# Attention tile and router of a small vision-transformer block: half the mixing products, stacked high and low parts, first loads in three pieces, new hand-written orders

## Chip, cores, metric

One core of a Trainium2 chip runs the whole kernel. The metric is the device time of one execution in microseconds (us). TensorE is called PE, VectorE DVE, ScalarE ACT, GpSimd POOL and SyncE SP; the profile does the same.

## The reference, cut to what matters

64 images of 64x64 pixels become 16 tokens each, 1,024 tokens of 256 features, in eight tiles of 128 tokens (eight images). One block follows: attention with 16 heads of 16 features, within an image, and a mixture of 8 experts, all of them computed for every token, of which 4 count.

```python
h = patches @ W.T + b + pos_emb
a = layernorm(h)
q, k, v = split(a @ w_in.T)
num = exp(rope(q) @ rope(k).T / 4)                  # 16 heads, 16 keys per image
den = sum(exp(q @ k.T / 4))
y = (num / den) @ v @ w_out.T
h = h + layernorm(y + a) * gamma + beta
x = layernorm(h)
logits = x @ router_weight.T + router_bias
combine = softmax over the 4 greatest logits, 0 elsewhere
gate, up = split(x @ gate_up_proj[e].T + gate_up_bias[e])
act = (clip(up, -7, 7) + 1) * min(gate, 7) * sigmoid(1.702 * min(gate, 7))
out = h + sum_e combine[e] * (act @ down_proj[e].T + down_bias[e])
```

## The kernel before

Each engine runs a list of named jobs in the order in which it is written out in `tensor_order`, `vector_order`, `scalar_order` and `pool_order`. An engine never passes a job that waits. The jobs of the attention part, for tile t of 128 tokens:

- `tok` t: PE multiplies six 128-wide chunks of patches by `wtok`, in float32 (two passes, so 12 matmul records). DVE adds the position row and takes the statistics, POOL takes the root and writes the normalised tile `x1`.
- `x1T` t: PE transposes `x1`; ACT writes the high part `xh` (F32R, a reduced float32), DVE the rest `xl`. A product is then made of three F32R matmuls (high by high, high by low, low by high), in `split_product` (L428 to L430).
- `q`, `k` for half and chunk: PE multiplies; DVE turns them (shuffle, times cosine, times sine: L846, L847, L849), POOL adds and zeroes the rows of the other head (`qz`) or adds (`kr`). ACT keeps the plain ones.
- `v` t: ACT copies it into `vz` twice, the even heads into one array, the odd ones into another, whose other places are zero (a memset of POOL at the start).
- `scores` t: 4 bf16 matmuls lay a mask, then 64 float32 matmuls of 32x32 by 64 columns (128 records). ACT takes the exponential into `e_sb`.
- `den` t: DVE sums, inverts and spreads the denominators. `rT` t: PE transposes them (L592), ACT copies them to `rden_t` (L684).
- `mix` t: 64 float32 matmuls of 32x32 by 32 columns (128 records, L583): for each of 16 places one with the even heads of `vz` and one with the odd, summed in PSUM. DVE multiplies the sum by `rden_t` into `yt` (L863) and signals `y_ready`, on which the next `scores` of PE waits, since it writes the same banks, and `proj` t, since it reads `yt`.
- `proj` t, `norm2` t, `x2T` t: the output product, both layer norms (DVE and POOL), and the second transpose.

The router (`logits`, `lgT`, `compare`, `equal`, `rank`, `router`, `pick`) makes the weights of half a batch (four tiles) at a time. `cTf` transposes them and `downb` multiplies them by the experts' down biases in float32. The experts run in 64 steps: `ga` p and `up` p are six F32R matmuls of 512 columns each, DVE's `g`, `u` and `m`, ACT's `sil` and `ah` and POOL's `al` make the activation in two parts, and `dn` is twelve F32R matmuls of 256 columns. `split` makes the two parts of an expert's weights, on ACT and POOL. Steps 0 to 16 are woven by hand between the attention jobs; from step 17 on the order is regular.

PSUM: four banks in turn for small jobs; `scores` holds another four, shared by `scores`, `mix` and `rT`, and later by the experts. SP issues all loads, the patches of tile 0 and `wtok` in two halves first.

## Time and profile before

| | |
|---|---|
| median of 3 runs (lowest to highest) | 392.21 us (391.07 to 396.57) |
| the profiled execution: device time | 396.21 us |
| its span in the trace | 394.4 us, so 1.8 us lie around it |
| mean granted clock of TensorE | 0.968 of full speed |
| PE busy | 369.0 us (94% of the span) |
| DVE, ACT, POOL busy | 243.4, 145.5, 209.9 us |

The times below are microseconds from the start of the span. A matmul record of the profile has a modelled end, so what one costs is read from the distance between two starts, not from its duration.

### The profile page before, as it was taken

The page shows a single profiled execution, that of the slowest core. Times are in us where ns is not written, and L with a number is a line of the kernel's source. Part 1 is how long each engine was busy: PE and PEld are TensorE (multiplying, and loading weights), DVE is VectorE, ACT ScalarE, POOL GpSimd, SP SyncE. Part 2 cuts the span into 40 slices and gives each one's busy share as a digit, 9 for nine tenths or more (in the row PEclk, how much of TensorE's full clock was granted, in tenths as well). Part 3 has the DMA queues.
Part 4 walks back from the last instruction along what each step waited for, and adds up shares of the span by engine and source line. Part 5 has one row for each costly group of instructions (what it writes and reads, how often), then busy time and mean ns, then how long its engine had stood idle before and what let it go on. Part 6 is the DMA issues. An engine that isn't in the chain of part 4 may idle for free.

```text
span 394.4 us, 9473 instructions
## 1 busy us (share of the span) xinstructions
PE 369.0 (94%) x3932; PEld 315.5 (80%) x3932; DVE 243.4 (62%) x470; ACT 145.5 (37%) x255; POOL 209.9 (53%) x196
## 2 busy tenths in 40 slices
PE   4998697689988999999999999999999999999996
PEld 3887576567766888888988888888988888888885
DVE  0568457865978586586566554655647557465564
ACT  1115314325556341633343433423424423433221
POOL 2578534956774173544666356546545654662321
PEclk9999969959988999999999999999999999999999
DMA  7830100113210006020122201202310000000011
GB/s 233 312 118 31 57 3 3 30 32 83 84 57 2 3 0 215 16 65 27 43 67 54 55 28 55 70 10 55 79 29 1 2 0 2 0 2 0 1 51 58
DMA packets 10863, 20.04 MB, mean 51 GB/s; under 512 B 1338, under 2 KB 3140, under 8 KB 10820
## 3 DMA queue, kind: packets, MB, share of 16 engines
q1 hardware_dynamic: 10820, 19.43, 15.9%
q8 instruction: 31, 0.51, 0.5%
q14 instruction: 12, 0.10, 0.1%
HBM read 18.38 MB, written 1.05 MB: 49 GB/s over the span
## 4 chain that ended last, share of the span: by engine, by line
PE 84%; DVE 5%; POOL 3%; issue 3%; ACT 2%; DMA 1%; DVEq 0%; SPq 0%; ACTq 0%
PE bank L428 10%; PE bank L429 9%; PE bank L430 9%; PE scores L428 6%; PE scores L429 6%; PE scores L430 6%; PE bank L508 5%; PE bank L461 5%; PE bank L463 5%; PE bank L462 5%; PE scores L462 3%; PE scores L461 3%; PE scores L463 3%; PE scores L568 3%; PE scores L583 2%
## 5 line engine op out<-in xcount | busy, mean ns | idle before, releaser
L787 POOL TENSOR_TENSOR halves<-first,halves 128x512 fp32r<-128x512 f32 x63 | 83.1, 1320 | 122.5 <-ACT halves L716 108.7
L710 ACT ACTIVATE first<-first 128x512 f32<-128x512 f32 x64 | 40.5, 633 | 133.9 <-DVE first L941 133.8
L428 PE MATMUL bank<-xh,whi 128*128 128x512 f32 x160 | 64.4, 403 | 0.1
L941 DVE TENSOR_SCALAR first<-bank,bias 128x512 f32<-128x512 f32 x40 | 30.0, 749 | 55.4 <-PE bank L430 55.4
L429 PE MATMUL bank<-xl,whi 128*128 128x512 f32 x160 | 63.2, 395 | 0.0
L777 POOL TENSOR_TENSOR wlo<-raw,whi 128x512 fp32r<-128x512 f32 x48 | 62.8, 1313 | 0.0
L430 PE MATMUL bank<-xh,wlo 128*128 128x512 f32 x160 | 62.8, 392 | 0.0
L954 DVE SCALAR_TENSOR_TENSOR first<-first 128x512 f32<-128x512 f32 x64 | 48.7, 761 | 2.4 <-POOL halves L787 2.3
L716 ACT CAST halves<-first 128x512 fp32r<-128x512 f32 x64 | 39.6, 619 | 26.0 <-PE bank L463 16.3
L461 PE MATMUL bank<-whi,halves 128*128 128x256 f32 x152 | 43.7, 287 | 0.3 <-POOL halves L787 0.3
L462 PE MATMUL bank<-wlo,halves 128*128 128x256 f32 x152 | 43.4, 286 | 0.0
L463 PE MATMUL bank<-whi,halves 128*128 128x256 f32 x152 | 43.4, 286 | 0.0
L730 POOL TENSOR_TENSOR rstd<-ve,power 128x1 f32<-128x1 f32 x24 | 16.1, 670 | 43.1 <-DVE ve L804 43.0
L428 PE MATMUL scores<-xh,whi 128*128 128x512 f32 x96 | 37.7, 392 | 0.0
L429 PE MATMUL scores<-xl,whi 128*128 128x512 f32 x96 | 37.6, 392 | 0.0
L430 PE MATMUL scores<-xh,wlo 128*128 128x512 f32 x96 | 37.3, 389 | 0.0
L941 DVE TENSOR_SCALAR first<-scores,bias 128x512 f32<-128x512 f32 x24 | 18.0, 751 | 30.5 <-PE scores L430 30.5
L428 PEld LDWEIGHTS bank<-xh,whi 128*128 128x128 f32 x160 | 30.5, 191 | 6.5 <-issue 0.8
L430 PEld LDWEIGHTS bank<-xh,wlo 128*128 128x128 f32 x160 | 30.3, 190 | 6.7
L429 PEld LDWEIGHTS bank<-xl,whi 128*128 128x128 f32 x160 | 30.5, 190 | 4.9
L946 DVE TENSOR_SCALAR first<-bank,bias 128x512 f32<-128x512 f32 x40 | 29.9, 748 | 4.5 <-PE bank L430 4.3
L461 PEld LDWEIGHTS bank<-whi,halves 128*128 128x128 f32 x152 | 29.4, 194 | 2.6 <-issue 0.5
(147 smaller groups left out, 728.5 us busy)
## 6 DMA issues: line engine op xcount, KB each, us to landing
raw<-in_wffn SPq DMA_DIRECT2D x40, 256.0 KB, 2.7
raw<-in_x SPq DMA_DIRECT2D x8, 384.0 KB, 5.0
raw<-in_wffn SPq DMA_DIRECT2D x8, 260.0 KB, 2.7
out<-h SPq DMA_DIRECT2D x8, 128.0 KB, 1.8
second<-in_wtok SPq DMA_DIRECT2D x2, 384.0 KB, 4.8
raw<-in_wqkv SPq DMA_DIRECT2D x1, 768.0 KB, 7.8
wo<-in_wo SPq DMA_DIRECT2D x1, 256.0 KB
pos<-in_pos SPq DMA_DIRECT2D x1, 128.0 KB, 6.2
```

Source lines behind the costliest of these rows:

```text
L428: nc.tensor.matmul(dst, wh, xhi, start=first, stop=False)
L429: nc.tensor.matmul(dst, wh, xlo, start=False, stop=False)
L430: return nc.tensor.matmul(dst, wl, xhi, start=False, stop=last)
L461: nc.tensor.matmul(y, ah[:, m, cols], high, start=m == 0, stop=False)
L462: nc.tensor.matmul(y, ah[:, m, cols], low, start=False, stop=False)
L463: return nc.tensor.matmul(y, al[:, m, cols], high, start=False, stop=m == IC - 1)
L710: nc.scalar.activation(swish[:, at % 2], gate[:, at % 2], ACT.Silu, scale=ALPHA)\
L716: nc.scalar.copy(ah[:, at % 4], act[:, at % 2]).then_inc(ah_ready, 1)
L777: nc.gpsimd.tensor_tensor(wlo[e % 2][:, cols], source_of(e, k), whi[e % 2][:, cols].bitcast(F32), ALU.subtract).then_inc(wlo_ready, 1)
L787: nc.gpsimd.tensor_tensor(al[:, at % 4], act[:, at % 2], ah[:, at % 4].bitcast(F32), ALU.subtract).then_inc(al_ready, 1)
L941: nc.vector.tensor_scalar(gate[:, at % 2], gate_ps[buffer_of(at)], bias[e % 2][:, at % IC:at % IC + 1], LIMIT, ALU.add, ALU.min).then_inc( ...
L954: nc.vector.scalar_tensor_tensor(out=act[:, at % 2], in0=up[:, at % 2], scalar=1.0 - LIMIT, in1=swish[:, at % 2], op0=ALU.max, op1=ALU.mul ...
```

## The change

1. **Mix.** `vz` goes; ACT copies `v` once, whole, into `v_sb`. `mix` makes 32 float32 matmuls of 32x32 by 64 columns: each head's values by the exponentials of both heads of the pair. ACT copies the turned denominators twice, once times the even mask and once times the odd one. DVE multiplies 128x512 numbers instead of 128x256 (now signalling `mix_read`, on which PE's next `scores` waits), and a second DVE instruction adds the two halves into `yt` and signals `y_ready`.
2. **Router and down biases.** The router's weights stand in one F32R operand twice, high part in rows 0 and low part from row 32 on, so `logits` takes four F32R matmuls, not six; `lgT` transposes 64 rows instead of 8; DVE adds the two parts. `cTf` transposes 96 columns (weights high, high, low), `bdown` has 96 rows, and `downb` is one F32R matmul per tile in place of one in float32. DVE's `pick` has two more small instructions and `lgT` one; POOL's `rwl` becomes a DVE instruction, with one more on `bdown_r`; ACT has a copy of `bdown`. `bdown` is loaded as 96 KB, not 8 KB.
3. **First loads.** Patches of tile 0 and `wtok` come in three pairs of 128 KB and 256 KB, and PE's `tok` 0 waits for one pair before each two chunks. SP issues six loads where it issued three.
4. **Orders.** All four lists are new up to about step 16.

```diff
 def tensor_order():
+        ("tok", 0), ("tok", 1), ("tok", 2), ("x1T", 0), ("tok", 3), ("x1T", 1), ("tok", 4), ("x1T", 2), ("x1T", 3),
+        ("q", (0, 0)), ("k", (0, 0)), ("tok", 5), ("q", (0, 1)), ("v", 0), ("k", (0, 1)), ("v", 1), ("v", 2),
+        ("tok", 6), ("v", 3), ("x1T", 4), ("scores", 0), ("tok", 7), ("v", 4), ("mix", 0), ("rT", 0), ("x1T", 5),
+        ("scores", 1), ("x1T", 6), ("mix", 1), ("x1T", 7), ("rT", 1), ("proj", 0), ("v", 5), ("scores", 2),
+        ("q", (1, 0)), ("k", (1, 0)), ("proj", 1), ("mix", 2), ("v", 6), ("rT", 2), ("q", (1, 1)), ("scores", 3),
+        ("k", (1, 1)), ("mix", 3), ("rT", 3), ("v", 7), ("proj", 2), ("x2T", 0), ("proj", 3), ("scores", 4),
+        ("x2T", 1), ("mix", 4), ("x2T", 2), ("rT", 4), ("proj", 4), ("x2T", 3), ("scores", 5), ("ga", 0),
+        ("logits", 0), ("up", 0), ("lgT", 0), ("ga", 1), ("mix", 5), ("rT", 5), ("up", 1), ("ga", 2), ("x2T", 4),
+        ("proj", 5), ("up", 2), ("scores", 6), ("ga", 3), ("mix", 6), ("rT", 6), ("up", 3), ("ga", 4), ("x2T", 5),
+        ("proj", 6), ("up", 4), ("scores", 7), ("ga", 5), ("dn", (0, 0)), ("dn", (0, 1)), ("mix", 7), ("rT", 7),
+        ("dn", (0, 2)), ("up", 5), ("proj", 7), ("cTf", 0), ("dn", (0, 3)), ("ga", 6), ("up", 6), ("ga", 7),
+        ("x2T", 6), ("x2T", 7), ("up", 7), ("ga", 8), ("up", 8), ("ga", 9), ("logits", 1), ("up", 9), ("ga", 10),
...
 def vector_order():
+        ("tok", 0), ("tok", 1), ("tok", 2), ("tok", 3), ("wsplit", 0), ("x1T", 0), ("wsplit", 1), ("x1T", 1),
+        ("x1T", 2), ("x1T", 3), ("tok", 4), ("q", (0, 0)), ("k", (0, 0)), ("tok", 5), ("q", (0, 1)), ("k", (0, 1)),
+        ("tok", 6), ("x1T", 4), ("den", 0), ("tok", 7), ("mix", 0), ("den", 1), ("x1T", 5), ("x1T", 6), ("x1T", 7),
+        ("mix", 1), ("proj", 0), ("norm2", 0), ("den", 2), ("q", (1, 0)), ("proj", 1), ("mix", 2), ("k", (1, 0)),
+        ("norm2", 1), ("den", 3), ("q", (1, 1)), ("k", (1, 1)), ("mix", 3), ("proj", 2), ("x2T", 0), ("norm2", 2),
+        ("proj", 3), ("den", 4), ("norm2", 3), ("mix", 4), ("x2T", 1), ("rw", 0), ("x2T", 2), ("x2T", 3), ("proj", 4),
...
 def pool_order():
+        ("tok", 0), ("tok", 1), ("tok", 2), ("beta", 0), ("tok", 3), ("q", (0, 0)), ("tok", 4), ("k", (0, 0)),
+        ("q", (0, 1)), ("k", (0, 1)), ("beta", 1), ("tok", 5), ("tok", 6), ("beta", 2), ("tok", 7), ("proj", 0),
+        ("split", (0, 0)), ("beta", 3), ("split", (0, 1)), ("split", (0, 2)), ("proj", 1), ("q", (1, 0)), ("beta", 4),
+        ("norm2", 0), ("k", (1, 0)), ("norm2", 1), ("q", (1, 1)), ("k", (1, 1)), ("proj", 2), ("norm2", 2),
+        ("proj", 3), ("split", (0, 3)), ("split", (0, 4)), ("split", (0, 5)), ("norm2", 3), ("split", (1, 0)),
...
 # SP
-            sp.dma_start(patches[:, 0], A_x[0]).then_inc(patch_in[0], 16)
-            for c in range(DK):
-                sp.dma_start(wtok[:, c], A_wtok[:, c * FK // DK:(c + 1) * FK // DK]).then_inc(wtok_in[c], 16)
+            for c in range(FK // 2):
+                two = slice(c * 2 * P, (c + 1) * 2 * P)
+                sp.dma_start(raw[0][:, two], A_x[0, :, two]).then_inc(first_in[c], 16)
+                sp.dma_start(wtok[:, 2 * c:2 * c + 2], A_wtok[:, 2 * c:2 * c + 2]).then_inc(first_in[c], 16)
...
 # PE, tok
-                        if at == 0 and k % (FK // DK) == 0:
-                            pe.wait_ge(wtok_in[k // (FK // DK)], 16)
+                        if at == 0 and k % 2 == 0:
+                            pe.wait_ge(first_in[k // 2], 32)
...
 # PE, scores
-                        pe.wait_ge(y_ready, at)
+                        pe.wait_ge(mix_read, at)
...
 # PE, mix
-                        for y in range(2):
-                            for i in range(4):
-                                d = c * P + 32 * i
-                                for j in range(4):
-                                    rows = slice(32 * j, 32 * j + 32)
-                                    col = c * 64 + y * 32
-                                    last = nc.tensor.matmul(scores[32 * i:32 * i + 32, j, 256 + c * 32:288 + c * 32],
-                                                            vz[rows, at % TPH, y, d:d + 32],
-                                                            e_sb[rows, i, 0, col:col + 32],
-                                                            start=(y == 0), stop=(y == 1))
+                        for i in range(4):
+                            d = c * P + 32 * i
+                            for j in range(4):
+                                rows = slice(32 * j, 32 * j + 32)
+                                last = nc.tensor.matmul(scores[32 * i:32 * i + 32, j, 256 + c * 64:320 + c * 64],
+                                                        v_sb[rows, at % TPH, d:d + 32],
+                                                        e_sb[rows, i, 0, c * 64:c * 64 + 64], start=True, stop=True)
...
 # PE, logits
-                        last = split_product(bank(job), rwh[:, k], rwl[:, k], xh[:, k, cols], xl[:, k, cols],
-                                             k == 0, k == DK - 1)
+                        nc.tensor.matmul(bank(job), rwh[:, k], xh[:, k, cols], start=k == 0, stop=False)
+                        last = nc.tensor.matmul(bank(job), rwh[:, k], xl[:, k, cols], start=False, stop=k == DK - 1)
...
 # ACT, v and rT
-                    for y in range(2):
-                        own = [a.rearrange("p (g y n) -> p g y n", y=2, n=DH)[:, :, y]
-                               for a in (vz[:, at % TPH, y], bank(job)[:, 0:D])]
-                        last = nc.scalar.copy(*own)
-                    last.then_inc(freed(job), 1)
+                    nc.scalar.copy(v_sb[:, at % TPH], bank(job)[:, 0:D]).then_inc(freed(job), 1)
...
-                    nc.scalar.copy(rden_t[:], scores[:, 0:DK, 384:512]).then_inc(rden_t_ready, 1)
+                    turned = scores[:, 0:DK, 384:512].rearrange("p c (j q) -> p c j q", q=32)
+                    for y, own in ((0, even), (1, odd)):
+                        last = nc.scalar.activation(rden_t[:, :, :, y].rearrange("p j c q -> p c j q"), turned, ACT.Copy,
+                                                    scale=own)
+                    last.then_inc(rden_t_ready, 1)
...
 # DVE, mix
-                                            ALU.mult).then_inc(y_ready, 1)
+                    nc.vector.tensor_tensor(mixed_sb[:].rearrange("p j c y q -> p j (c y q)"), scores[:, :, 256:384],
+                                            rden_t[:].rearrange("p j c y q -> p j (c y q)"), ALU.mult)\
+                        .then_inc(mix_read, 1)
+                    dve.wait_ge(mix_read, at + 1)
+                    nc.vector.tensor_tensor(yt[:, at % 2].rearrange("p c (j q) -> p j c q", q=32), mixed_sb[:, :, :, 0],
+                                            mixed_sb[:, :, :, 1], ALU.add).then_inc(y_ready, 1)
```

## Rows read from the trace of the kernel before

**Rows 1.** The page, part 1: busy time, share of the span, instructions.

```profile
PE 369.0 (94%) x3932; PEld 315.5 (80%) x3932; DVE 243.4 (62%) x470; ACT 145.5 (37%) x255; POOL 209.9 (53%) x196
```

**Rows 2.** Busy time in stretches: span, PE, PEld, DVE, ACT, POOL, granted clock, DMA, GB/s.

```profile
48.70:55.50 6.80, 6.80 (x141) 4.81 (x142) 4.56 (x14) 1.02 (x1) 2.25 (x4) 0.50 0.01 2
55.50:79.40 23.90, 17.85 (x698) 13.85 (x696) 17.48 (x43) 8.55 (x19) 15.44 (x17) 1.00 0.06 15
79.40:89.70 10.30, 8.82 (x274) 6.87 (x275) 5.81 (x16) 3.12 (x8) 6.79 (x8) 0.50 0.12 30
...
143.30:185.40 42.10, 41.72 (x229) 34.93 (x229) 28.83 (x49) 15.84 (x26) 20.70 (x17) 1.00 0.22 70
```

**Rows 3.** The chain that ended last, parts of 40 to 83: start, us, what it was.

```profile
40.53 1.24 POOL kr L757
...
42.01 0.59 PE scores L559 x4
...
74.53 1.44 DVE h L879
...
82.92 0.96 PE scores L559 x4
```

**Rows 4.** PE in order of time: start, us, what; `mix` 5 and two of `downb`.

```profile
101.37 1.29 PE L583 MATMUL scores<-e_sb,vz 32*32 32x32 f32 x128
102.58 0.44 PE L592 MATMUL scores<-const,rden_d 128*128 128x128 f32 x2
...
183.41 1.99 PE L629 MATMUL scores<-bdown,x 8*128 8x256 f32 x8
185.41 0.47 PE L428 MATMUL bank<-xh,whi 128*128 128x512 f32 x1
```

**Rows 5.** PE in order of time: the 64-column matmuls of `scores` 5, and `lgT`.

```profile
93.96 0.80 PE L568 MATMUL scores<-second,kr 32*32 32x64 f32 x60
...
95.36 0.41 PE L616 MATMUL bank<-const,x 8*128 8x8 f32 x4
```

**Rows 6.** PE in order of time: `q` of half 0 starts; F32R matmuls, 512 and 256 columns.

```profile
27.16 0.59 PE L428 MATMUL bank<-xh,halves 128*128 128x512 f32 x1
...
28.51 0.40 PE L430 MATMUL bank<-xh,halves 128*128 128x512 f32 x1
28.74 0.28 PE L428 MATMUL bank<-halves,xh 128*128 128x256 f32 x1
28.86 0.27 PE L429 MATMUL bank<-halves,xh 128*128 128x256 f32 x1
```

**Rows 7.** Groups on DVE, ACT and POOL, 0 to 190: busy, mean ns | idle before.

```profile
L847 DVE TENSOR_TENSOR ropec<-bank,const 128x512 f32<-128x512 f32 x8 | 5.4, 673 | 0.0
...
L863 DVE TENSOR_TENSOR yt<-scores,rden_t 128x256 f32<-128x256 f32 x8 | 3.4, 423 | 8.8 <-ACT rden_t L684 8.7
...
L684 ACT COPY rden_t<-scores 128x256 f32<-128x256 f32 x8 | 3.0, 371 | 12.8 <-PE scores L592 12.8
...
L733 POOL TENSOR_SCALAR x<-h,mv,rstd 128x256 f32<-128x256 f32 x16 | 20.2, 1260 | 1.7
```

**Rows 8.** PE in order of time: `mix` 3, cut in two.

```profile
74.95 1.00 PE L583 MATMUL scores<-e_sb,vz 32*32 32x32 f32 x94 [1.11 <-ACT e_sb L680]
77.02 0.43 PE L583 MATMUL scores<-e_sb,vz 32*32 32x32 f32 x34 [1.07 <-issue]
```

**Rows 9.** The page, part 3: queues, packets, MB, share of 16 engines.

```profile
q8 instruction: 31, 0.51, 0.5%
```

**Rows 10.** All engines in order of time, 0 to 11: the first loads and the first tile.

```profile
1.16 0.89 SPq L376 DMA_DIRECT2D second<-in_wtok  x2
...
5.19 10.95 PE L508 MATMUL bank<-second,raw 128*128 128x256 f32 x36 [5.19 <-DMA second<-in_wtok]
```

**Rows 11.** As rows 2, for the first tiles.

```profile
5.20:11.10 5.90, 5.90 (x14) 4.73 (x15) 0.76 (x2) 0.00 (x0) 0.00 (x0) 1.00 0.82 303
11.10:16.00 4.90, 4.90 (x24) 4.26 (x24) 2.04 (x8) 0.83 (x1) 2.73 (x4) 1.00 1.01 378
```

More of the change, by code:

```diff
@@ L230, in build @@
         rwh = sb("rwh", [P, DK, P], F32R)
-        rwl = sb("rwl", [P, DK, P], F32R)
-        bdown = sb("bdown", [EXPERTS, D])
+        bdown = sb("bdown", [3 * 32, D])
+        bdown_r = sb("bdown_r", [3 * 32, D], F32R)
         wo = sb("wo", [P, DK, D])
@@ L285, in build @@
         comb = sb("comb", [P, NT, EXPERTS])
-        flat_x1 = x1[0:EXPERTS].rearrange("p t n -> p (t n)")
-        cTf = [flat_x1[:, 0:HALF], flat_x1[:, 3 * HALF:4 * HALF]]
-        lgT = [flat_x1[:, HALF:2 * HALF], flat_x1[:, 2 * HALF:3 * HALF]]
+        comb_r = sb("comb_r", [P, NT, 3, 32], F32R)
+        flat_x1 = x1[:].rearrange("p t n -> p (t n)")
+        cTf = [sb(f"cTf{i}", [3 * 32, HALF], F32R) for i in range(2)]
+        lgT = [flat_x1[0:2 * 32, HALF:2 * HALF], flat_x1[0:2 * 32, 2 * HALF:3 * HALF]]
         const_in, rows_in, wqkv_in, small_in = (sem(n) for n in ("const_in", "rows_in", "wqkv_in", "small_in"))
         apart_in = sem("apart_in")
-        wtok_in = [sem(f"wtok_in{c}") for c in range(DK)]
+        first_in = [sem(f"first_in{c}") for c in range(FK // 2)]
         patch_in = [sem(f"patch_in{i}") for i in range(4)]
@@ L417, in claim @@
                     pe.wait_ge(exped, count_before("scores", job))
-                    pe.wait_ge(y_ready, count_before("mix", job))
+                    pe.wait_ge(mix_read, count_before("mix", job))
             def quiet(job, count):
@@ L448, in gate_up @@
                     pe.wait_ge(free[RING + src], total[RING + src])
-                    pe.wait_ge(y_ready, NT)
+                    pe.wait_ge(mix_read, NT)
                 for c in range(DK):
@@ L468, in room_for @@
                     pe.wait_ge(free[RING + i], total[RING + i])
-                    pe.wait_ge(y_ready, NT)
+                    pe.wait_ge(mix_read, NT)
                 elif n < 2:
@@ L615, in _ @@
                     for i in range(TPH):
-                        last = nc.tensor.transpose(bank(job)[:, i * EXPERTS:(i + 1) * EXPERTS],
-                                                   lgT[at][:, i * P:(i + 1) * P], ident[0:EXPERTS, 0:EXPERTS])
+                        last = nc.tensor.transpose(bank(job)[:, i * 64:(i + 1) * 64], lgT[at][:, i * P:(i + 1) * P],
+                                                   ident[0:64, 0:64])
                     last.then_inc(ready, 1)
@@ L621, in _ @@
                     for i in range(TPH):
-                        last = nc.tensor.transpose(bank(job)[0:EXPERTS, i * P:(i + 1) * P],
-                                                   comb[:, at * TPH + i], ident)
+                        parts = comb_r[:, at * TPH + i].rearrange("p s e -> p (s e)").bitcast(F32)
+                        last = nc.tensor.transpose(bank(job)[0:3 * 32, i * P:(i + 1) * P], parts, ident)
                     last.then_inc(ready, 1)
@@ L628, in _ @@
                         cols = slice((at % 2 * 2 + i) * P, (at % 2 * 2 + i + 1) * P)
-                        last = nc.tensor.matmul(bank(job)[:, i * D:(i + 1) * D], cTf[at // 2][:, cols], bdown[:],
+                        last = nc.tensor.matmul(bank(job)[:, i * D:(i + 1) * D], cTf[at // 2][:, cols], bdown_r[:],
                                                 start=True, stop=True)
@@ L697, in _ @@
                     arrived(act_eng, job)
-                    nc.scalar.copy(lgT[at], bank(job)[0:EXPERTS, :]).then_inc(freed(job), 1)
+                    nc.scalar.copy(lgT[at], bank(job)[0:2 * 32, :]).then_inc(freed(job), 1)
                 elif kind == "router":
@@ L704, in _ @@
                     arrived(act_eng, job)
-                    nc.scalar.copy(cTf[at], bank(job)[0:EXPERTS, :]).then_inc(freed(job), 1)
+                    nc.scalar.copy(cTf[at][:], bank(job)[0:3 * 32, :]).then_inc(freed(job), 1)
                 elif kind == "sil":
@@ L1007 @@
     rw = np.zeros((P, DK, P), np.float32)
-    rw[:, :, 0:EXPERTS] = rows(np.asarray(L0_ffn_router_weight).T, DK)
+    bdown = np.zeros((3 * 32, D), np.float32)
+    for part in range(2):
+        rw[:, :, part * 32:part * 32 + EXPERTS] = rows(np.asarray(L0_ffn_router_weight).T, DK)
+    for part in range(3):
+        bdown[part * 32:part * 32 + EXPERTS] = np.asarray(L0_ffn_down_proj_bias)
     arrays = {
```

90 lines of the change are left out of this document (41 added, 49 removed), and 49 rows, old and new, of the table order.

## The prediction

> **What bounds the kernel now.** I read the share of busy time first, then the same by stretches, then the chain that ended last, then single jobs of PE in order of time. PE is busy 94% of the span, the next engine 62% [rows 1]; the reader should see there that PE has some 25 us left to lose outside its work. By stretches they lie early: between 55.5 and 79.4 PE is busy for 17.9 of 23.9 us, between 143.3 and 185.4 for 41.7 of 42.1 [rows 2], and after 185.4 the regular expert steps run back to back. So in the last two thirds only fewer or shorter PE instructions help; in the first third the order and the chains between the engines count as well.
>
> A second loss is PE's clock. Between 48.7 and 55.5 and between 79.4 and 89.7 the granted clock is 0.50 [rows 2], so 1.2 GHz and not 2.4. The first shown follows a time in which PE ran small matmuls and waited for the attention chain, the second a stretch in which it was idle for a quarter. The mean clock of 0.968 over 394.4 us makes 2 x 0.032 x 394.4 = 25 us of half clock, in four such stretches (two are shown). PE was nearly always busy in them, so they cost up to half of it, some 11 us. The first tile is at that level too, although the column shows 1.00: 14 records in 5.9 us are 0.42 us each, then 24 in 4.9 us 0.20 [rows 11].
>
> The chain that ended last shows what held PE early [rows 3]: `scores` 0 starts at 42.0, right behind POOL's last `kr`, and `scores` 4 at 82.9, behind a row of DVE and POOL steps and `proj` 3. The orders, not PE's work, place these two starts.
>
> **Part 1, mix.** `mix` 5 issues 128 records in 102.58 - 101.37 = 1.21 us, 9.5 ns each [rows 4]. The new one has 64 records, of 64 columns. `scores` 5 has such: 128 records from 93.96 to 95.36, 10.9 ns each [rows 5]. That gives 64 x 10.9 = 0.70 us, and by 9.5 ns 0.61. I take 0.70, since the shape is the same: a gain of 0.51 us, 4.1 us for eight (4.8 by the other end).
>
> The Trainium skill (TensorE: Matmul & The Clock Gate, Part 1, on issue floors) says that starts of matmuls never come closer than about 25 ns however small they are. By that rule a mix would take 64 x 25 = 1.6 us before and 0.8 after, a gain of 6.4 us for eight. The row of `mix` 5 disagrees: its 64 matmuls, two records each, took 1.21 us, 19 ns a matmul.
>
> Against this stands a longer chain. DVE multiplies 128x512 from PSUM (0.67 us by L847) where it multiplied 128x256 (0.42), and adds 128x256 more, 0.42 by the same row, with a wait between, 0.07 [rows 7]: 0.25 us until `mix_read`, 0.74 until `y_ready`. ACT makes two copies of 0.37 [rows 7] for one: 0.37 more. So the next `scores` may start 0.62 - 0.51 = 0.1 us later than before if it has nothing else to wait for, and `proj` 0.6 later. Eight times that is 1 us and 5 us if all is on the path; nothing, where filler jobs cover it. DVE has 8 x 0.74 = 6 us more work in a part where it is busy for 17.5 of 23.9 us [rows 2]. ACT's `v` copy gets a little shorter, POOL's first memset is off the path; both at nothing, with PE waiting for DMA or other engines then.
>
> The change also thins PE's instruction stream. 3932 matmuls and as many weight loads [rows 1] over 31 packets of 0.51 MB in queue q8 [rows 9] are 254 records a packet: q8 brings PE's instructions, and one `mix` eats a whole packet in 1.2 us. `mix` 3 was cut in two by a stop of 1.07 us that waited for nothing visible [rows 8]; four such stops within jobs cost about 4.8 us. With half the instructions some of them should go; I count half, 2.4 us, between 0 and 4.8.
>
> The Trainium skill (Runtime: NRT & Kernel Launch, Instruction fetch mechanics) says that instructions come in blocks of 16 KiB, 256 of them, and that the fetch is mostly hidden. The packet size agrees with the 254 records above. By its second half the stops have another cause and stay, which takes the 2.4 us away again.
>
> **Part 2, router and biases.** `downb`: eight records in 2.0 us, 0.25 each [rows 4]; 16 in all, 4.0 us. Eight F32R matmuls of 256 columns at 0.12 [rows 6] are 0.95. Gain 3.0 us, in the PE-bound part, so the whole counts. `logits`: four F32R matmuls of 512 columns fewer at 0.23 [rows 6], 0.9 us; half of it in the PE-bound part. `lgT` moves 64 columns where it moved 8; 8 x 0.05 = 0.4 at most, 0.1 taken. DVE's three to five small instructions more per half batch cost under 1 us each time (the dearest like the 0.42 row) and stand in `pick`, `lgT`, on which only `cTf`, `take` and the router wait: nothing, as PE has 8 expert steps queued. If DVE is late there, they cost up to 1.5. ACT's extra `bdown_r` copy, at most 0.37, sits ahead of `scores` 0, at about 37, and waits for a load that SP issues in the first dozen microseconds: nothing. Sum of part 2: 3.6 us.
>
> **Part 3, first loads.** PE starts at 5.19, when 768 KB are in, at some 300 GB/s [rows 10, 11]. With 384 KB it starts about 384 KB / 0.30 = 1.3 us earlier, minus part of an issue more. SP needs 0.89 us for two loads [rows 10], so the three additional issues delay all later loads by 1.3 us: the second patches (needed when tile 0 ends, 5 us after PE's start) and the position rows. At half clock a chunk pair takes 4 x 0.42 = 1.7 us, longer than its 384 KB. I take 1.1 us of gain; between 0 (the later loads decide) and 2.5 (the clock rises earlier too).
>
> **Part 4, orders.** PE does the same jobs; what can go is idle time and half clock. I walked through the new order by hand with the durations above (a `tok` 12 x 0.22 = 2.6 us, a `q` or `k` 6 x 0.23, `scores` 1.9 with its mask, exponential and the like about 1.0, a POOL pass 1.26 [rows 7], `kr` 1.24 [rows 3]), letting each job wait for its inputs and its engine.
> - Before, `q` of half 0 starts at 27.16 [rows 6], after seven `tok`. Now it stands behind five: 27.2 - 5.2 - 1.1 = 20.9; but `x1T` 3 has to come through DVE, POOL, ACT and DVE again, so 22.5. The turning of q and k on DVE and POOL takes the 14.9 us again (27.16 to 42.01), so `scores` 0 is at 37, 5 us earlier, with one `tok` (2.6) left to do behind it.
> - `scores` 4 comes at 73.5 in place of 82.9. What is late there is POOL: two `norm2` lie ahead of the last q and k.
> - `up` 7 ends at 127.9 in place of 143.3 [rows 2], 15.4 us earlier, with DVE and PE close to each other all the way.
>
> The walk holds parts 1 and 3 and half of `logits`, but no half clock and no stop. Before had 11 us and 4.8 us of these. PE is idle less in the walk, but not full, so half clock will come again; I put back half of each, 5.5 + 2.4, less a tenth that hides in waits, 7 us: 15.4 - 7 = 8.4. Ends: nothing put back, 15.4, and all of it put back, 0. Behind 143.3, `downb` and the second `logits` give 3.0 + 0.5, with 0.2 for `lgT` and a late transpose taken off: 3.3.
>
> **Sum.** 8.4 + 3.3 = 11.7 us. The profiled execution takes 394.4 + 1.8 = 396.2, so its like would be 384.5. The median of the runs is 392.2, 4 us under the profiled one, whose clock may have been worse than usual; the difference goes from the median: **380.5 us**.
>
> **Rivals.**
> - A, the walk is right in full: little half clock, no stops. 392.2 - 18.7 = 373.5. For it: fewer instructions and less idle time. Against: PE still waits once or twice per tile.
> - B, the early part is bound by DVE and POOL, not by the order: what is taken from PE's mix turns into waits for the longer DVE step, and only part 2 and the first loads remain: 3.3 + 1.1 = 4.4, so 388. For it: DVE's 17.5 of 23.9 us and 6 us more work; the 8.8 us that DVE waited for `rden_t` [rows 7] show that this chain is at times the bound.
> - C, slower: the mix chain decides for every tile. If no filler stands between `mix` and `proj` and `proj` and the norms feed what PE does next, 8 x (0.74 + 0.37) = 8.9 us are added and PE, with a third fewer small matmuls, is idle longer, so that half clock holds through the attention part: of the 85 us from 42 to 127, 18 more PE us at half clock cost 9. 392.2 + 8.9 + 9 - 4.4 - 4.1 = 401.5. It decides from the point where PE idles longer between `scores` 0 and `up` 7 than it did before. For it: the second half-clock stretch came behind such waits [rows 2, 3]. Against: there are jobs between in the new order.
> - D, the count of matmuls decides and not their columns: a new mix takes 32 x 19 ns = 0.61 us by [rows 4], 0.1 us less each, 0.7 in the sum: 379.8, inside the forecast. A fixed floor for each matmul is the rule of the Trainium skill's page on TensorE named above; by its 25 ns a mix would take 0.8 us, and the sum would be 381.3.
>
> **Chances.** Forecast 0.55 (376 to 385), A 0.17, B 0.20, C 0.06, D 0.02. The range 373 to 389 leaves out C and what lies beyond A and B, together less than 2 in 10. Faster by over 2% (under 384.4; two per cent is about what a measurement of this kernel can tell from no change) are the forecast but for its upper edge, A and D: 0.73; within 2%, B and that edge: 0.21; slower by over 2%, C: 0.06.
>
> **What would show it.** In the changed trace: `mix` of 64 records in 0.65 to 0.75 us at full clock; `downb` records 0.12 us apart; L847-like 0.67 us for the first DVE step of `mix`; PE's start at 4.1; `scores` 0 near 37, `scores` 4 near 74, `up` 7 ending before 137; fewer stops without a releaser; half clock in the sum under 20 us. The prediction is wrong if `scores` 4 does not come at least 5 us earlier, if PE waits for `yt` or `rden_t` longer than before in most tiles, or if half clock grows.

## The result and the profile after

**The change makes the kernel faster by 0.8%, not by 3%.** Over 20 runs of each, the changed kernel has a median of 391.72 us (389.32 to 393.63) and the one before 394.91 (391.07 to 397.18): a ratio of 0.992 [0.990, 0.994]. Ratios, here and below, leave out a kernel's slow runs, those more than 1.5% above its fastest, while the medians are over all runs. The forecast was 380.5 us, with a range of 373 to 389; the median lies above it. The profiled execution after took 389.32 us (span 387.5), the lowest of its 20, and the one before 396.21 (span 394.4), above its median. So 6.9 us between the two traces stand for about 3.2 between the medians, and I read the traces for where time lies, not for how much the change is worth.

The page after, parts 1 and 3, answers to [rows 1, 9]:

```profile
PE 362.9 (94%) x3408; PEld 307.9 (79%) x3408; DVE 249.1 (64%) x486; ACT 146.6 (38%) x254; POOL 210.1 (54%) x195
...
q8 instruction: 27, 0.44, 0.5%
```

PE has 6.1 us less to do, DVE 5.7 more. The parts themselves did nearly what was forecast. PE in order of time, `mix` 5, `lgT` and a `downb` pair [rows 4, 5]:

```profile
99.16 0.46 PE L616 MATMUL scores<-const,x 64*128 64x64 f32 x4
...
101.14 0.85 PE L584 MATMUL scores<-e_sb,v_sb 32*32 32x64 f32 x64
101.93 0.44 PE L592 MATMUL scores<-const,rden_d 128*128 128x128 f32 x2
...
160.77 0.64 PE L629 MATMUL scores<-bdown_r,cTf 96*128 96x256 f32 x4
161.25 0.39 PE L430 MATMUL bank<-xh,whi 128*128 128x512 f32 x1
```

From one start to the next, `mix` takes 0.79 us where it took 1.21, and the four records of two `downb` take 0.48, 0.12 each, where eight took 2.0.

What did not come is the early part. The same stretches as in [rows 2], then the second stretch at half clock, `scores` 0 to `up` 7 as a whole, and the tail:

```profile
48.70:55.50 6.80, 6.31 (x204) 5.09 (x186) 3.19 (x8) 3.03 (x7) 0.00 (x0) 0.50 0.01 2
...
55.50:79.40 23.90, 19.30 (x453) 14.84 (x452) 22.63 (x50) 10.57 (x20) 19.65 (x21) 0.93 0.14 35
...
79.50:96.60 17.10, 13.58 (x346) 9.44 (x345) 12.57 (x34) 4.31 (x8) 13.84 (x16) 0.50 0.25 65
...
40.00:140.00 100.00, 87.88 (x1853) 67.73 (x1852) 79.62 (x184) 43.01 (x75) 61.80 (x65) 0.86 0.12 34
...
139.90:182.00 42.10, 41.23 (x244) 35.91 (x244) 30.24 (x55) 19.22 (x33) 23.91 (x20) 1.00 0.24 75
```

The reader should see DVE in the second row: busy for 22.6 of 23.9 us, where it was 17.5 before [rows 2]. PE still idles there for 4.6 us. Then comes a stretch of 17.1 us at 0.50 in place of 10.3. The mean clock is 0.964, so half clock is 2 x 0.036 x 387.5 = 28 us in the sum, 3 more than before. From 40 to 140 DVE is busy for 79.6 us, 10 more than in the same stretch of the trace before:

```profile
40.00:140.00 100.00, 85.11 (x2343) 67.46 (x2342) 69.54 (x166) 41.36 (x73) 58.41 (x63) 0.88 0.12 35
```

The chain that ended last, parts of 39 to 80 [rows 3]:

```profile
39.61 0.59 PE scores L562 x4
...
57.85 1.62 DVE h L877
...
65.00 0.70 DVE mixed_sb L859
...
71.09 0.26 DVE rden L850
71.45 1.21 issue
...
76.45 0.61 DVE mixed_sb L859
77.09 0.88 DVE yt L863
...
79.33 0.92 PE scores L562 x4
```

From 54.6 to 79.3 this chain lies almost wholly on DVE; the 1.21 us of "issue" at 71.45 lie inside a DVE copy of 1.34 us, shown below. `scores` 4 starts at 79.3 (before 82.9), and `up` 7 ends at 139.9 (before 143.3). From there to the end it is 247.6 us against 251.1: 3.5 us, as forecast. The early part gave 3.4 us in these two traces, where 8.4 were forecast.

Three DVE instructions of that chain are far longer than others of their own kind. All engines in order of time, after; the rows of DVE and of POOL:

```profile
55.33 0.42 DVE L863 TENSOR_TENSOR yt<-mixed_sb 128x256 f32<-128x256 f32 x1
...
57.85 1.61 DVE L877 SCALAR_TENSOR_TENSOR h<-z,rstd,h 128x256 f32<-128x256 f32 x1 [0.51 <-DVE z L872]
57.90 1.28 POOL L773 TENSOR_TENSOR wlo<-raw,whi 128x512 fp32r<-128x512 f32 x1
...
65.34 1.26 POOL L751 TENSOR_TENSOR ropec<-ropec,ropes 128x512 f32<-128x512 f32 x1
65.72 1.17 DVE L863 TENSOR_TENSOR yt<-mixed_sb 128x256 f32<-128x256 f32 x1
...
71.32 1.26 POOL L756 TENSOR_TENSOR kr<-ropec,ropes 128x512 f32<-128x512 f32 x1
71.38 1.34 DVE L852 COPY rden_d<-rden 128x256 f32<-128x256 f32 x1
```

With POOL idle at 55.33 (its passes there end at 47.7 and start again at 57.0) the new second step of `mix` takes 0.42 us. At 65.72, beside a POOL pass that ends at 66.60, the same instruction takes 1.17 and ends at 66.89. The other two end 0.28 and 0.14 us after the POOL pass beside them. `h` is recorded 0.05 us ahead of its POOL pass, so the trace does not show there which came first. Groups on DVE and ACT, 0 to 190, after [rows 7]:

```profile
L877 DVE SCALAR_TENSOR_TENSOR h<-z,rstd,h 128x256 f32<-128x256 f32 x8 | 7.9, 986 | 1.5 <-DVE z L872 1.5
...
L863 DVE TENSOR_TENSOR yt<-mixed_sb 128x256 f32<-128x256 f32 x8 | 5.5, 694 | 0.3
L859 DVE TENSOR_TENSOR mixed_sb<-scores,rden_t 128x512 f32<-128x512 f32 x8 | 5.5, 688 | 3.5 <-ACT rden_t L680 3.5
...
L680 ACT ACTIVATE rden_t<-scores,const 128x256 f32<-128x256 f32 x16 | 6.7, 470 | 15.1 <-PE scores L592 15.0
```

The Trainium skill (SBUF — State Buffer, Who interferes with whom) has a rule for this: a DVE instruction with two inputs in SBUF and a GpSimd instruction that reads SBUF take turns for one port pair, and the one that comes second waits for all of the other; with one input in PSUM DVE is not held. This trace agrees for `yt`: its three long ones, 0.87, 1.17 and 1.39 us, each start while a POOL pass runs, and the other five took 0.42 to 0.43 (one of them starts in the last 0.1 us of a pass). `yt` was 0.42 us before, with `scores` in PSUM as one input (mean 423 [rows 7]); now both are in SBUF, and it has a mean of 694 ns and a maximum of 1390.

### The profile page after: what moved, and what is told of

Its sections match the earlier page's. It is cut to its first block, busy times and chain, and to the rows that moved or that the text cites. A ratio compares the mean times of both kernels' runs of the same rounds, so it can differ in the third digit from the quotient of the medians.

```text
span 387.5 us, 8448 instructions
## 1 busy us (share of the span) xinstructions
PE 362.9 (94%) x3408; PEld 307.9 (79%) x3408; DVE 249.1 (64%) x486; ACT 146.6 (38%) x254; POOL 210.1 (54%) x195
## 4 chain that ended last, share of the span: by engine, by line
PE 76%; DVE 9%; POOL 4%; issue 3%; SPq 2%; ACT 2%; DMA 2%; DVEq 0%; ACTq 0%
PE bank L430 9%; PE bank L431 9%; PE bank L432 9%; PE scores L430 6%; PE scores L431 6%; PE scores L432 6%; PE bank L463 5%; PE bank L465 5%; PE bank L464 5%; PE scores L464 3%; PE scores L463 3%; PE scores L465 3%; PE scores L571 3%; DMA raw<-in_x 2%; PE bank L511 1%
## 5 line engine op out<-in xcount | busy, mean ns | idle before, releaser
L962 DVE SCALAR_TENSOR_TENSOR first<-first 128x512 f32<-128x512 f32 x64 | 46.2, 721 | 1.4 <-DVE first L954 0.5
L463 PE MATMUL bank<-whi,halves 128*128 128x256 f32 x152 | 43.2, 284 | 0.5 <-POOL halves L783 0.5
L465 PE MATMUL bank<-whi,halves 128*128 128x256 f32 x152 | 43.0, 283 | 0.0
```

The lines of the kernel that those rows point to most:

```text
L463: nc.tensor.matmul(y, ah[:, m, cols], high, start=m == 0, stop=False)
L465: return nc.tensor.matmul(y, al[:, m, cols], high, start=False, stop=m == IC - 1)
L962: nc.vector.scalar_tensor_tensor(out=act[:, at % 2], in0=up[:, at % 2], scalar=1.0 - LIMIT, in1=swish[:, at % 2], op0=ALU.max, op1=ALU.mul ...
```

## The experiments

All ratios are to the kernel before, timed on the same chip beside the kernel in question. "Clock" is the median granted clock over a kernel's timed runs; the kernel before has 0.968 to 0.970. E8, E11, E16 and E18 leave out the odd heads' part of the sum or its denominators, so they give another result and serve to time a step only.

| kernel | ratio [95%] | median us | clock |
|---|---|---|---|
| the change | 0.992 [0.990, 0.994] | 391.7 | 0.960 |
| E1 new orders alone | 0.998 [0.995, 1.001] | 394.2 | 0.964 |
| E2 all but the orders | 1.022 [1.017, 1.028] | 404.5 | 0.960 |
| E3 mix alone | 1.016 [1.011, 1.021] | 401.4 | 0.962 |
| E4 router and biases alone | 1.004 [1.000, 1.007] | 396.9 | 0.968 |
| E5 first loads alone | 1.001 [0.997, 1.004] | 397.1 | 0.968 |
| E6 change, old loads | 0.989 [0.985, 0.994] | 391.8 | 0.958 |
| E7 change, old mix | 0.994 [0.990, 0.998] | 393.4 | 0.963 |
| E8 change, short DVE and ACT steps | 0.989 [0.984, 0.994] | 391.3 | 0.961 |
| E9 change, 40 unused matmuls | 0.994 [0.991, 0.997] | 392.7 | 0.984 |
| E10 before, 29 unused | 0.989 [0.984, 0.994] | 392.6 | 0.988 |
| E11 = E8 with E9's 40 | 0.979 [0.976, 0.982] | 386.2 | 0.991 |
| E12 = E7 with E9's 40 | 0.989 [0.986, 0.993] | 390.8 | 0.996 |
| E13 change, 33 unused | 0.994 [0.991, 0.996] | 392.4 | 0.986 |
| E14 other join, 33 unused | 0.992 [0.989, 0.995] | 392.8 | 0.983 |
| E15 other join | 0.989 [0.985, 0.993] | 390.7 | 0.956 |
| E16 change, short ACT step, 33 | 0.991 [0.988, 0.994] | 392.5 | 0.982 |
| E17 old mix, old loads, 40 | 0.989 [0.983, 0.994] | 391.6 | 0.996 |
| E18 change, short DVE step, 40 | 0.983 [0.979, 0.987] | 389.0 | 0.991 |

**E1 to E5: the parts alone.** Each puts one part of the change, or all but one, on the kernel before. E1 takes the five order functions (and, as these orders ask, moves the low half of the router weights from POOL to DVE); E2 takes the rest. E3, E4 and E5 are the parts of that rest:

```diff
# E1
-        ("tok", 0), ("tok", 1), ("tok", 2), ("x1T", 0), ("tok", 3), ("tok", 4), ("tok", 5), ("x1T", 1), ("x1T", 2),
+        ("tok", 0), ("tok", 1), ("tok", 2), ("x1T", 0), ("tok", 3), ("x1T", 1), ("tok", 4), ("x1T", 2), ("x1T", 3),
...
# E2 = E3 + E4 + E5. E3
+                    nc.vector.tensor_tensor(mixed_sb[:].rearrange("p j c y q -> p j (c y q)"), scores[:, :, 256:384],
...
# E4
-                                                   lgT[at][:, i * P:(i + 1) * P], ident[0:EXPERTS, 0:EXPERTS])
...
+                        last = nc.tensor.matmul(bank(job)[:, i * D:(i + 1) * D], cTf[at // 2][:, cols], bdown_r[:],
...
# E5
-            sp.dma_start(patches[:, 0], A_x[0]).then_inc(patch_in[0], 16)
+                sp.dma_start(raw[0][:, two], A_x[0, :, two]).then_inc(first_in[c], 16)
```

> The kernel before with the four new orders alone (the mix, the router, the down biases and the first loads as before; the router weights' low part is made on DVE in one instruction, where the new order has it). Theory 1, the longer steps of DVE and ACT for the mix eat the gain that the orders bring: then the orders alone gain more than the whole change, ratio 0.975 to 0.99 to before (385 to 391). Theory 2, the new orders themselves are no better than the old ones while DVE and POOL are the bound of the attention part: ratio 0.997 to 1.01. Both: the first scores start by 40.

> The change with the old orders: new mix, new router and biases, first loads in three pieces (DVE's step on the router weights stands behind mix 4). Theory 1: the router, the biases and the first loads give 3.5 to 4.5, the mix costs 0 to 5, so a ratio of 0.99 to 1.003. Theory 2: all of the work taken from PE is kept, 3.5 + 4.1 + 1.1 = 8.7 us, a ratio near 0.978.

> The kernel before with the new mix alone, old orders. Theory 1: no gain or a loss, ratio 1.00 to 1.015, PE waiting longer for yt and for the product. Theory 2: the 0.5 us of each mix are gained, ratio 0.985 to 0.993.

> The kernel before with the stacked router and down biases alone, old orders. Both theories: 3.0 us from the down biases and 0.5 to 0.9 from the logits, ratio 0.990 to 0.993. If the attention part absorbs nothing of it and DVE's additional small steps cost, 0.995.

> The kernel before with the first loads in three pairs alone. The prediction's step: PE starts 1.1 us earlier and keeps it, ratio 0.997. Theory 3, the three additional issues put off the next patches by as much, so that PE waits at tiles 1 to 4 instead: ratio 1.00 to 1.01, PE starting near 4.1 and the first q no earlier than 27.

Neither half of the change helps by itself: the orders give 0.2%, with an interval that holds no change, and the parts cost 2.2%. The parts add up (1.6 + 0.4 + 0.1 = 2.1%), the two halves do not: 2.2 - 0.2 = 2.0% slower would be their sum, and together they are 0.8% faster. So 2.8%, 11 us, lie in how orders and durations fit each other. No expectation had this: E2 and E4 came out slower than all that was named for them (up to 1.003 and 0.995). Why `mix` costs 1.6% in the old orders is seen in what PE waits for in E3, 40 to 140 (total us, times, longest), beside the same of the kernel before and of the change. The profiled execution of E3 took 405.11 us, above its median, so its waits may be somewhat longer than usual:

```profile
PE bank L597 <- DVE yt L862: 9.0, 5, 2.4
PE scores L590 <- DVE rden_d L851: 3.2, 2, 2.9
PE scores L597 <- DVE yt L862: 2.2, 2, 1.3
```

Before:

```profile
PE bank L599 <- DVE yt L863: 3.9, 4, 1.6
PE scores L583 <- issue: 2.7, 3, 1.3
PE scores L559 <- issue: 1.8, 1, 1.8
```

The change:

```profile
PE bank L599 <- DVE yt L863: 4.3, 2, 2.7
PE scores L562 <- DVE mixed_sb L859: 2.0, 2, 1.5
...
PE scores L571 <- issue: 0.8, 2, 0.5
```

In the old orders the longer step goes straight into PE's waits for `yt`, 11.2 us in place of 3.9. This is rival C's mechanism: 1.6% is 6.4 us net of what PE saves, where C's figures make it 8.9 - 4.1 = 4.8 without its half clock and 13.8 with it. The new orders bring the waits for `yt` back to about what they were (4.5 us in all). The same rows show that the stops without a releaser shrank: inside `scores` and `mix`, from the 4.5 us shown and one more of 1.2 to 1.6 (0.8, 0.5 and 0.3). Other traces part the two causes of this. All such stops of PE from 40 to 140 come to 6.6 us before, 4.0 in E1 (orders alone) and 3.8 in E3 (`mix` alone). With the orders and fillers the same, E12 with the old mix has 6.2 and E9 with the new one 2.4.

E4 also tells that the 3 us of `downb` are not PE's alone to give. Behind `up` 7 its trace has 251.7 us, as much as before, although a `downb` there has two records in place of four. What PE waits for in E4, 137 to 200:

```profile
PE bank L429 <- DVE first L956: 2.0, 2, 1.4
PE bank L462 <- POOL halves L787: 0.8, 1, 0.8
PE scores L624 <- DVE comb_r L924: 0.7, 1, 0.7
PE scores L617 <- ACT x L700: 0.5, 1, 0.5
```

Before, this list held 0.3 us in all. With the new orders the 3.5 us stay (E7's tail is 247.6 us too), and the orders without the edit do not give them (E1's tail is 251.1).

The first loads give nothing that shows, in E5 as in E6 below. PE in order of time in the change, with the wait ahead of a row in brackets, and DVE's first instruction:

```profile
4.11 7.63 PE L511 MATMUL bank<-second,raw 128*128 128x256 f32 x24 [4.11 <-DMA second<-in_wtok]
12.20 2.86 PE L511 MATMUL bank<-second,raw 128*128 128x256 f32 x12 [0.46 <-DMA raw<-in_x]
...
19.68 1.53 PE L511 MATMUL bank<-second,raw 128*128 128x256 f32 x6 [1.45 <-DMA raw<-in_x]
...
10.78 0.43 DVE L813 TENSOR_TENSOR pos<-pos,tokb 128x256 f32<-128x256 f32 x1 [10.78 <-DMA tokb<-in_tokb]
```

PE starts 1.08 us earlier, as forecast, and gives 1.9 us back to patches that come late; the position rows are in at 10.8 in place of 9.5.

**E6 to E8: the change less one thing.** E6 has the old loads, E7 the old mix. E8 keeps the new matmuls but makes the steps behind them as short as before:

```diff
-                    for y, own in ((0, even), (1, odd)):
-                        last = nc.scalar.activation(rden_t[:, :, :, y].rearrange("p j c q -> p c j q"), turned, ACT.Copy,
-                                                    scale=own)
+                    nc.scalar.copy(rden_t[:, :, :, 0].rearrange("p j c q -> p c j q"), turned).then_inc(rden_t_ready, 1)
...
+                    own = scores[:, :, 256:384].rearrange("p j (c y q) -> p j c y q", c=DK, y=2)[:, :, :, 0]
+                    nc.vector.tensor_tensor(yt[:, at % 2].rearrange("p c (j q) -> p j c q", q=32), own,
+                                            rden_t[:, :, :, 0], ALU.mult).then_inc(y_ready, 1)
```

> The whole change but for the first loads, which are as before. The prediction's step: 1.1 us slower than the whole change, ratio 0.995 to before. Theory 3: as fast or faster, 0.985 to 0.992, with no wait of PE for patches at tiles 1 to 4.

> The whole change but for the mix, which is as before (new orders, router and biases, first loads). Theory 1, the longer steps of DVE and ACT cost more than PE gains, in the new orders too: faster than the whole change, ratio 0.98 to 0.99 to before. Theory 4, the new orders hide the longer steps: slower than the whole change by the PE time of 4 us, ratio 1.00.

> The whole change, but the mix's steps behind PE are as short as before: ACT copies the turned denominators once and DVE multiplies 128x256 in one instruction, so the odd heads' part of the sum is left out. PE's work is that of the change. It gives the price of the longer steps. Theory 1: 5 us or more below the whole change, ratio near 0.978. Theory 4 (hidden): within 2 us of it, 0.987 to 0.992.

All three lie level with the change within the intervals. Taken by itself, E8 would say that the longer steps cost 0.3%, with anything from nothing to some 0.8% possible. But its trace shows another cover in their place. The chain of E8 ahead of `scores` 4:

```profile
66.88 0.72 POOL rstd L726
67.60 1.25 POOL ropec L748
...
73.47 1.25 POOL kr L753
...
79.04 0.82 POOL second L750
79.87 1.24 POOL kr L753
...
81.34 1.00 PE scores L562 x4
```

Now POOL is the bound from 66.9 to 81.1, and a half-clock stretch of 20.5 us follows from 78.1. PE idles, the clock falls, and what the shorter steps gave seems to be lost to both; the next four kernels test it.

**E9 to E12: hold the clock.** If half clock hides the cost, the test is to hold the clock by other means. These kernels put matmuls of 512 columns on data at hand, whose result nothing reads, at seven places where PE waits in the change (six in E10, on the kernel before):

```diff
+            fillers = {('scores', 1): (('x1T', 6), 6), ('mix', 1): (('x1T', 7), 3), ('scores', 3): (('k', (1, 1)), 3), ('rT', 3): (('v', 7), 7), ('proj', 3): (('proj', 3), 7), ('mix', 4): (('x2T', 2), 3), ('proj', 4): (('proj', 4), 11)}
...
+                if job in fillers:
+                    into, count = fillers[job]
+                    if before[into]:
+                        pe.wait_ge(freed(into), before[into])
+                    for _ in range(count):
+                        nc.tensor.matmul(bank(into), wqh[:, 0, 0:P], wqh[:, 0, P:P + 512], start=True, stop=True)
```

> The whole change, with 40 F32R matmuls of 512 columns added (9.2 us of PE time at full clock) whose results nothing uses, put where PE waits for another engine: 6 ahead of scores 1, 3 ahead of mix 1, 3 ahead of scores 3, 7 ahead of rT 3, 7 ahead of proj 3, 3 ahead of mix 4, 11 ahead of proj 4. Theory 5, the gain went into half clock that PE's idle time brings (17 us of it at 79 to 97): half clock falls from 27 to 31 us to under 15 and the time by 4 to 8 us, ratio 0.972 to 0.982 to before. Theory 6, the clock is not what holds the attention part: the added work costs nothing or up to 4 us, ratio 0.99 to 1.00.

> The kernel before, with 29 such unused matmuls (6.7 us of PE time) where its PE waits: ahead of scores 0, proj 0, mix 3, rT 3, proj 3 and proj 4. Theory 5: mean clock over 0.98, ratio 0.985 to 0.992. Theory 6: 1.00 to 1.01.

> The whole change with both: the mix's short steps (the odd heads' part left out) and the 40 unused matmuls. If the longer steps were hidden by half clock alone, it is 4 us or more below the filled change; if POOL's steps take their place it is within 1.5 us of it.

> The change without the new mix, with the 40 unused matmuls. With the clock held, the new mix is worth its 4.1 us of PE time only where PE is the bound: theory 1 says that this kernel is as fast as the filled change or faster; if the mix is worth its PE time it is 3 to 4 us slower.

One row each for 40 to 140 (columns as in [rows 2]), to be read beside the change's row above. E9:

```profile
40.00:140.00 100.00, 89.19 (x1876) 68.04 (x1875) 79.38 (x178) 41.24 (x71) 57.72 (x63) 0.95 0.12 34
```

E11:

```profile
40.00:140.00 100.00, 92.97 (x1898) 72.48 (x1896) 74.81 (x176) 39.47 (x67) 62.07 (x65) 0.95 0.12 35
```

E12:

```profile
40.00:140.00 100.00, 91.59 (x2403) 72.87 (x2402) 73.56 (x175) 39.59 (x71) 60.57 (x64) 1.00 0.13 35
```

By their median clocks, half clock is 2 x 0.040 x 390 = 31 us in the change and 12.5 us in E9, as it was meant to be, and still E9 is not faster (4 to 8 us were expected if the clock alone hid the gain). Four cells, from the ratios, with E8 timed on another chip than E9 and E11: with its long steps the change stands at 0.992 as it is and at 0.994 with the clock held; with short steps at 0.989 and at 0.979. The short steps alone give 0.3%, the held clock alone nothing; both together give 1.3%, 5 us. DVE's chain and the clock stand side by side as bounds, and each hides the other. With the clock held, the longer steps cost 0.994 - 0.979 = 1.5%, 5.8 us. E12 fits this: the old mix has the short steps but gives back PE's 8 x 0.42 = 3.4 us, so it should be some 5.8 - 3.4 = 2.4 us faster than E9; the ratios say 0.4%, 1.7 us, with intervals that overlap a little. So once PE's clock is held, the new mix saves nothing that shows, and by the medians it costs more than it saves. E10, 29 unused matmuls on the kernel before, has 0.989, but from four of its six runs; over all six the medians give 0.994 (392.55 to 394.84). So it stands level with the whole change, and how much of its gain is sure is open.

**E13 to E16: a mended filler and another join.** In E9 the seven matmuls ahead of `rT` 3 waited for a bank. E9, PE's waits, 60 to 80:

```profile
PE bank L510 <- DVE ropec L851: 3.7, 1, 3.7
```

E13 leaves these seven out. E14 and E15 join the halves by another route. PE's `mix` writes the even and the odd heads' parts into places apart, ACT copies the odd heads' part with a mask, DVE adds it to the even part (from PSUM, 128x256) and multiplies by `rden_t`, 128x256. E15 has no fillers. E16 is E13 with the short ACT step.

```diff
# E13, beside E9: the entry ('rT', 3): (('v', 7), 7) of fillers is gone
...
# E14, E15
+                    nc.scalar.activation(odd_sb[:].rearrange("p j c q -> p j (c q)"), scores[:, :, 320:384], ACT.Copy,
+                                         scale=odd)
+                    nc.scalar.copy(rden_t[:].rearrange("p j c q -> p c j q"), turned).then_inc(rden_t_ready, 1)
...
+                    nc.vector.scalar_tensor_tensor(out=mixed_sb[:].rearrange("p j c q -> p j (c q)"), in0=ours,
+                                                   scalar=even, in1=odd_flat, op0=ALU.mult,
+                                                   op1=ALU.add).then_inc(mix_read, 1)
...
# E16
+                    nc.scalar.copy(rden_t[:, :, :, 0].rearrange("p j c q -> p c j q"), turned).then_inc(rden_t_ready, 1)
...
+            nc.gpsimd.memset(rden_t[:], 1.0)
```

> The whole change with the unused matmuls, but not the 7 ahead of rT 3, which waited for a bank: 33 are left. If that wait spoilt the filled change, it is now 2 to 4 us faster than the whole change, ratio 0.983 to 0.987 to before. If DVE is the bound once the clock is held, it stays at 0.990 to 0.994.

> As the 33-filler kernel, with another way to join the halves, the result kept: ACT copies the odd heads' half times the odd mask and the denominators once, DVE adds the even half times the even mask to it (128x256, signals mix_read) and multiplies by the denominators (128x256). DVE has 0.27 us less for each tile, ACT 0.1. If DVE's time is the price: 1.5 to 3 us below the 33-filler kernel.

> The whole change with this other way to join the halves, without fillers. By what the short chain did without fillers (0.5 us): the same as the whole change within 1 us, the rest turning into half clock.

> As the 33-filler kernel, but ACT copies the turned denominators once, for the even heads (the odd heads' part is multiplied by a constant 1, so the sum is another). It prices ACT's second copy. If DVE is the bound: within 1 us of the 33-filler kernel. If the latency of the chain is: 2 us or more below it.

The wait for the bank was not what held E9 back: E13 is level with it. The other join is not clearly better (0.992 and 0.989 against 0.994 and 0.992): its DVE part is shorter, 0.48 + 0.49 us in E15 and 0.48 + 0.69 in E14 for 0.69 + 0.69, but ACT's odd copy now stands ahead of DVE's first step. Whether that is why is not tried. ACT's part of the 5.8 us is small: E16 against E13 is 0.3%, 1 us, with overlapping intervals.

**E17 and E18: which engine.** E17 is E12 with the old loads as well. E18 is E9 with DVE's short step and ACT's two copies kept.

```diff
# E17
-            for c in range(FK // 2):
+            sp.dma_start(patches[:, 0], A_x[0]).then_inc(patch_in[0], 16)
...
# E18
+                    own = scores[:, :, 256:384].rearrange("p j (c y q) -> p j c y q", c=DK, y=2)[:, :, :, 0]
+                    nc.vector.tensor_tensor(yt[:, at % 2].rearrange("p c (j q) -> p j c q", q=32), own,
+                                            rden_t[:, :, :, 0], ALU.mult).then_inc(y_ready, 1)
```

> New orders, new router and biases, the mix and the first loads of the kernel before, and the 40 unused matmuls. From e12 (0.9893 with the new first loads) and e5 (the first loads give nothing): ratio 0.985 to 0.991 to before, so the fastest with the right result, or level with it.

> The whole change with 40 unused matmuls and DVE's part of the mix as short as before (one multiply of 128x256, the odd heads' part left out), ACT's two copies kept. If DVE's time is the price: near e11, ratio 0.979 to 0.984. If the two copies count as much: 0.986 to 0.992.

E18 at 0.983 is 1.1%, 4.2 us, below E9, with intervals apart. So most of the 5.8 us are DVE's, both of its steps together: no kernel shortens the second one alone. That one had 8 x 0.69 = 5.5 us in the change's trace, where 8 x 0.42 = 3.4 were forecast. E17, level with E12, says once more that the loads are worth nothing that shows. None of the versions that compute the whole result beats the change clearly: E6, E10, E12, E15 and E17 all stand at 0.989, with intervals that overlap the change's.

## Why the prediction missed, point by point

**The step that failed** is the 8.4 us of the early part in part 4: the walk's 15.4 us, less the 7 put back for half clock and stops ("I put back half of each"). Measured were 3.4 us in the two traces. The walk itself let each job wait for its inputs and its engine at mean durations, and from it came `scores` 4 at 73.5 (measured 79.3) and `up` 7 at 127.9 (measured 139.9). It was late from the start: `q` of half 0 begins at 24.1, not 22.5, and `scores` 0 at 39.6, not 37. PE had waited 1.9 us for patches by then, and 1.0 for `xl` of the last `x1T`. Two things more were wrong, and the correction was too small for all of it:
- The walk gave DVE 0.42 us for the new second step, by the row of an instruction that reads PSUM. As an instruction with both inputs in SBUF it took 0.69 on average, because it waits for POOL's passes. `h` L877 went from 0.79 to 0.99, and that comes with the orders, not with the mix: 0.98 in E1, 0.79 in E3. That is 2.2 + 1.5 = 3.7 us over the eight tiles, on an engine that was 95% busy from 55.5 to 79.4. The prediction said of the longer chain "nothing, where filler jobs cover it". With the clock held, E11 against E9 shows 5.8 us for the DVE and ACT steps together, E18 4.2 for DVE's alone.
- Half clock did not shrink by half, it grew from 25 to 28 us; E8, E9 and E11 show that this hides what shorter steps gain. Of the stops more than half went, so that part of the correction was not the fault.

What each of the named terms did:
- **Part 1.** 64 records in 0.79 us, not 0.70: 3.4 us for eight in place of 4.1. Right in kind. The first DVE step took 0.69 us (forecast 0.67); ACT's copies 0.47 each, not 0.37. The stops came down by more than forecast, 6.6 us in all of 40 to 140 to 1.6, where half of 4.8 was counted; by E1 and E3 the orders and the thinner stream share in this. What this freed turned into waits for DVE: the change's PE waits in this stretch are 11.9 us, against 14.8 before, stops included.
- **The 25 ns of the Trainium skill** (TensorE: Matmul & The Clock Gate, Part 1) give 0.8 us for the new mix (32 matmuls), and the trace has 0.79. But the old one ran 64 in 1.21 us, 19 ns each, so no such floor holds here. The other rule, of the Trainium skill (Runtime: NRT & Kernel Launch, Instruction fetch mechanics), would have left the stops. They came down from 6.6 to 1.6 us, with 27 packets in place of 31, and the mix alone makes 3.8 us of difference between E12 and E9, and 2.1 between E7 and the change (3.7 and 1.6). So fewer instructions do bring fewer stops; that the stops are fetches is still inferred.
- **Part 2 and the tail.** 3.5 us behind `up` 7, 3.3 forecast, `downb` 0.12 us a record as forecast. But E4 shows that in the old orders the same edit gives nothing there, as DVE and POOL steps take PE's place. That "the whole counts" holds with the new orders only.
- **Part 3.** Start at 4.11, as forecast, but 0 us of gain where 1.1 were taken; the lower bound, the later loads decide, is what happened.
- **The base.** The forecast started from 392.2, the median of three runs; over 20 it is 394.9. That alone made the forecast 2.7 us too low, and makes the gain to be judged 3.2 us against 11.7. Of the 11.2 us by which the forecast was off, 8.5 are gain that did not come.

**The rivals.** B, at 388 with 0.20, is what happened in its main mechanism: DVE (and, with DVE relieved, POOL) binds the early part, and the gain was to be 4.4 us; it was 3.2. That its number is near is in part luck. It took 3.3 + 1.1 us from part 2 and the first loads, and E4 and E5 show neither by itself; and it said "not by the order", where the same parts in the old orders (E2) are 2.2% slower. I gave it too little, although its best evidence, DVE busy for 17.5 of 23.9 us, stood in the rows. A needed DVE's collisions and half clock to vanish; E11, which leaves out the odd heads' part and holds the clock, reaches 8.3 us (0.979), not 18.7. C happens in the old orders (E2, E3), where `mix` alone costs 6.4 us, without C's 9 us of further half clock (E3's median clock is 0.962 against 0.968).

Of the three conditions named for being wrong, two came true: `scores` 4 came 3.6 us earlier and not 5, and half clock grew. The third, longer waits for `yt`, came true in E3 but not in the change (4.5 us in three waits, against 3.9 in four), as the chain held PE at `scores` and `rden_d` as well.

**What stays open.** The gain of E11 still falls short of the 11.7 us by 3.4. The loads (1.1) and the size of `mix` (0.7) account for 1.8; the rest is not settled. No kernel times the late start of the first tiles or the longer `h` by itself. Nor is it shown why the clock falls in some gaps and not in others.

## What to carry to other kernels

Before you trade matmuls for element-wise work, look for the engine that takes it over in the stretch where it lands, and price the new instruction by where its inputs lie: with both in SBUF, DVE waits for GpSimd, with one in PSUM it doesn't. When taking one suspect away moves nothing, take two away together: here neither shorter steps nor a held clock gave more than 0.3% alone, and both gave 1.3%. An order tuned for one set of durations and an edit that changes durations have to be timed together, since each alone can look worthless or harmful.

## What the hardware showed that I had not expected

- DVE's 128x256 instruction with both inputs in SBUF takes 0.42 us alone and up to 1.39 beside a POOL pass of 1.26; a 128x256 copy takes 0.29 alone and 1.34 so. The maxima of `yt` in E8, E11 and E18, with one input in PSUM, stay at 0.43.
- In the trace after, from 79.5 to 96.6, the granted clock was 0.50 throughout, although PE went on working in it (13.6 of 17.1 us busy).
- Some 30 to 40 unused matmuls of 0.23 us at PE's waits, up to 9 us of work, raise the median granted clock from 0.96 or 0.97 to 0.98 or more, and cost the kernel nothing that shows; with the short steps they gain 1.0% (E11 against E8). On the kernel before E10 has a gain of 1.1% [0.6, 1.6] from four runs, 0.6% over all six.
